# CLS token and embedding bias as one row, spread by TensorE; bias columns on another queue; pair 1's queries and keys packed

## The diff under test

The CLS token and the embedding bias come as one row of 384 floats, first on ScalarE's queue. TensorE multiplies it by a column of ones, which puts it on all partitions in the bank `q_ps`, and VectorE copies it to `rows`. The bias columns and the scale, 5 floats per partition, are fetched over GpSimd's queue. `pa` is gone. The bias transposes stand ahead of embedding 1. VectorE takes the CLS statistics and norm ahead of pair 0's, and the parity mask behind them. GpSimd packs the weights ahead of the slot powers and the late masks. Pair 1 uses the packed form.

```diff
--- before.py
+++ after.py
@@ -82,7 +82,11 @@
 
 
         wt = sb("wt", [128, PC, D])
-        pa = sb("pa", [128, width(FIELDS_A)])
+
+        rows_in = sb("rows_in", [1, 2 * D])
+        rows = sb("rows", [128, 2 * D])
+        ones = sb("ones", [1, 128])
+        cols = sb("cols", [128, 2 * KC + 1])
         pb = sb("pb", [DC + 1, width(FIELDS_B)])
 
 
@@ -91,13 +95,13 @@
         pd = sb("pd", [128, width(FIELDS_D)])
 
         def field(name):
-            for tile, fields in ((pa, FIELDS_A), (pb, FIELDS_B), (pc, FIELDS_C), (pd, FIELDS_D)):
+            for tile, fields in ((pb, FIELDS_B), (pc, FIELDS_C), (pd, FIELDS_D)):
                 if name in offsets(fields):
                     a, n = offsets(fields)[name]
                     return tile[:, a:a + n]
 
-        cls_in, b_tok, b_o, b_v = field("cls"), field("btok"), field("bo"), field("bv")
-        b_q, b_k, slot_scale = field("bq"), field("bk"), field("scale")
+        cls_in, b_tok, b_o, b_v = rows[:, 0:D], rows[:, D:2 * D], field("bo"), field("bv")
+        b_q, b_k, slot_scale = cols[:, 0:KC], cols[:, KC:2 * KC], cols[:, 2 * KC:2 * KC + 1]
         w_q = field("wq").rearrange("p (k n) -> p k n", k=KC)
         w_k = field("wk").rearrange("p (k n) -> p k n", k=KC)
         w_v = field("wv").rearrange("p (k n) -> p k n", k=KC)
@@ -210,7 +214,8 @@
         def logits_bank(p):
             return o_ps if p == PAIRS - 2 else q_ps
 
-        in_next, in_a, in_b, in_c, in_d = (sem(n) for n in ("in_next", "in_a", "in_b", "in_c", "in_d"))
+        in_next, in_rows, in_cols, in_b, in_c, in_d, rows_spread, rows_ready = (
+            sem(n) for n in ("in_next", "in_rows", "in_cols", "in_b", "in_c", "in_d", "rows_spread", "rows_ready"))
         in_first, in_wt = [sem("in_first_0"), sem("in_first_1")], [sem("in_wt_0"), sem("in_wt_1")]
         const_a, idle_ready, ones_ready, zeros_ready = (
             sem(n) for n in ("const_a", "idle_ready", "ones_ready", "zeros_ready"))
@@ -267,7 +272,7 @@
 
         CUT, LATE_CUT = 2, 3
 
-        PACKED = 2
+        PACKED = 1
         WAIT_INPUTS, WAIT_COPY, WAIT_NORM2, WAIT_DISP = 15, 4, 14, 3
         IDENT, POWERS, GROUP_MASK, CAUSAL, BLOCKS, EXPERT_MASK, CONSTANTS = 2, 5, 8, 12, 15, 18, 23
         LN1_STEPS, LN2_STEPS = 4, 6
@@ -338,6 +343,7 @@
                 then(pool.affine_select(out=tile, in_=tile, compare_op=compare, fill=fill, base=base,
                                         pattern=pattern, channel_multiplier=channel))
 
+            pool.dma_start(cols[:, :], pack_a[:, 2 * D:2 * D + 2 * KC + 1]).then_inc(in_cols, 16)
             then(pool.memset(ident[:, :], 0.0))
             keep(ident[:, :], ALU.not_equal, 1.0, 0, [[-1, 128]], 1)
             then(pool.memset(powers[:, 0:1], -0.5))
@@ -356,11 +362,12 @@
                      [[0, KC], [0, 2], [-1, NPATCH]], 1)
             assert made[0] == CAUSAL
 
-
-            then(pool.memset(block_mask[:, :, :], 0.0))
-            for b in range(2):
-                then(pool.memset(block_mask[64 * b:64 * b + 64, b, :], 1.0))
-            assert made[0] == BLOCKS
+            def image_mask():
+
+                then(pool.memset(block_mask[:, :, :], 0.0))
+                for b in range(2):
+                    then(pool.memset(block_mask[64 * b:64 * b + 64, b, :], 1.0))
+                assert made[0] == BLOCKS
 
             def late_masks():
                 then(pool.memset(expert_mask[:, :], 1.0))
@@ -427,12 +434,13 @@
                     pool.wait_ge(cls_step, CLS["xn"])
                 pool.tensor_tensor(relative_of(p)[:, :], xn[p % 2][:, :], cls_xn[:, :], ALU.subtract).then_inc(xrel_ready, 1)
 
+            power(c_rstd[:, 1:2], c_rstd[:, 0:1], powers[:, 0:1], cls_step, CLS["var_eps"])
             norm1_power(0)
-            power(c_rstd[:, 1:2], c_rstd[:, 0:1], powers[:, 0:1], cls_step, CLS["var_eps"])
             norm1_power(1)
+            pack_weights()
+            image_mask()
+            power(slot_ss[:, :, :], slot_ss[:, :, :], halves[:, :, :], slot_step, 2)
             late_masks()
-            power(slot_ss[:, :, :], slot_ss[:, :, :], halves[:, :, :], slot_step, 2)
-            pack_weights()
             norm1_power(2)
             residual(0)
             power(c2_s[:, 2:4], c2_s[:, 0:2], powers[:, 1:3], cls_step, CLS["norm2_3"])
@@ -469,8 +477,13 @@
                 for _ in range(n):
                     mm(bank[:, 0:2 * 128], idle[:, 0:128], idle[:, :], start=True, stop=True)
 
+            def spread_rows():
+                pe.wait_ge(in_rows, 16)
+                pe.wait_ge(ones_ready, 1)
+                mm(q_ps[:, 0:2 * D], ones[:, :], rows_in[:, :], start=True, stop=True).then_inc(rows_spread, 1)
+
             def turn_biases():
-                pe.wait_ge(in_a, 16)
+                pe.wait_ge(in_cols, 16)
                 for i, bias in enumerate((b_q, b_k)):
                     for m in range(KC):
                         at = i * D + m * DC
@@ -795,10 +808,11 @@
 
             pe.wait_ge(idle_ready, 1)
             keep_clock(WAIT_INPUTS, k_ps)
+            spread_rows()
             embedding(0, t_ps, True)
-            embedding(1, o_ps)
             pe.wait_ge(const_a, IDENT)
             turn_biases()
+            embedding(1, o_ps)
             turn_norm1(0, t_ps)
             keep_clock(WAIT_COPY, q_ps)
             pe.wait_ge(bias_rows, 1)
@@ -812,7 +826,7 @@
             values(0)
             masks(0)
             scores(0)
-            queries_and_keys(1)
+            packed_queries_and_keys(1)
             cls_turned(cls_vb, "v_turned")
             embedding(2, t_ps)
             turn_probs(0)
@@ -887,7 +901,8 @@
             dve.memset(idle[:, :], 0.0).then_inc(idle_ready, 1)
             dve.memset(ln1_t[0][DC:DC + 1, 1, :], 1.0)
             dve.memset(ln1_t[1][DC:DC + 1, 1, :], 1.0)
-            dve.memset(cls_ln_t[DC:DC + 1, 1, :], 1.0).then_inc(ones_ready, 1)
+            dve.memset(cls_ln_t[DC:DC + 1, 1, :], 1.0)
+            dve.memset(ones[:, :], 1.0).then_inc(ones_ready, 1)
             dve.memset(var_scale[:, 0:1], 1.0)
             dve.memset(var_scale[:, 1:2], float(D))
             dve.memset(var_shift[:, 0:1], LN_EPS)
@@ -986,6 +1001,7 @@
                 dve.wait_ge(slot_step, 4)
                 dve.reciprocal(slot_inv[:, :, :], slot_ss[:, :, :]).then_inc(slot_step, 1)
                 dve.wait_ge(slot_step, 5)
+                dve.wait_ge(in_cols, 16)
                 dve.tensor_scalar(slot_inv[:, :, :], slot_inv[:, :, :], slot_scale[0:DC], None, ALU.mult)\
                    .then_inc(slot_inv_ready, 1)
                 dve.wait_ge(slot_inv_ready, 1)
@@ -1207,12 +1223,14 @@
                 dve.wait_ge(y_done, n)
                 dve.tensor_tensor(h_all[:, p, :], y_bank[p][:, 0:D], h_all[:, p, :], ALU.add).then_inc(y_ready, 1)
 
+            dve.wait_ge(rows_spread, 1)
+            dve.tensor_copy(rows[:, :], q_ps[:, 0:2 * D]).then_inc(rows_ready, 1)
+            dve.wait_ge(rows_ready, 1)
+            cls_statistics()
+            norm1_statistics(0, t_ps)
+            cls_norm()
+            norm1(0)
             parity_mask()
-            dve.wait_ge(in_a, 16)
-            norm1_statistics(0, t_ps)
-            cls_statistics()
-            norm1(0)
-            cls_norm()
             norm1_statistics(1, o_ps)
             norm1(1)
             slot_squares()
@@ -1221,6 +1239,7 @@
             largest_scores(0)
             subtract_largest(0, 0)
             subtract_largest(0, 1)
+            queries_behind_keys(1)
             slot_directions()
             norm1_statistics(2, t_ps)
             cls_output()
@@ -1279,9 +1298,9 @@
 
         @block.scalar
         def _(act):
+            act.dma_start(rows_in[:, :], pack_a[0:1, 0:2 * D]).then_inc(in_rows, 16)
             for i, part in enumerate(PC_PARTS):
                 act.dma_start(xt_first[:, part, :], xt[0, :, part, :]).then_inc(in_first[i], 16)
-            act.dma_start(pa[:, :], pack_a).then_inc(in_a, 16)
 
             def load_table(function, into):
                 act.wait_ge(idle_ready, 1)
```

## The computation

```python
h = patchify(x) @ tok_W + tok_b                        # (16, 64, 192), 768 pixels per patch
h = concatenate([broadcast(cls_tok), h], axis=1)       # (16, 65, 192)
a = layernorm(h)
q, k, v = a @ Wq + bq, a @ Wk + bk, a @ Wv + bv        # 12 heads of 16
w = softmax(where(causal, q @ k.T, -inf) / 4)
h = h + (w @ v) @ Wo + bo
n = layernorm(h); xn = n / (|n| + 1e-6)
sp = slots / (|slots| + 1e-6) * scale
logits = xn @ sp                                       # 8 experts x 4 slots
D, C = softmax(logits over tokens), softmax(logits over slots)
Y = gelu((D.T @ xn) @ W_down + b_down) @ W_up + b_up
h = h + C @ Y
```

## The kernel as it stood

| | |
|---|---|
| time, median of 2 runs | 105.31 us (105.3 to 105.33) |
| the profiled execution: its own time | 105.81 us |
| the profiled execution: its span | 104.1 us |
| TensorE matmuls (PE) busy | 95.7 us, 92% |
| VectorE (DVE) busy | 76.4 us, 73% |
| ScalarE (ACT) busy | 53.5 us, 51% |
| GpSimd (POOL) busy | 34.7 us, 33% |
| chain that ended last | PE 70%, DVE 9%, DMA 4% |

### Profiler output for the unedited kernel

How to read it: one execution, slowest core, us unless ns; L and a number is a source line. 1 busy time by engine, 2 the same in 40 slices (tenths; PEclk the granted TensorE clock), 3 DMA queues, 4 the chain that set the end, 5 groups by cost and what they waited for, 6 DMA issues and landing times.

```text
span 104.1 us, 3305 instructions
## 1 busy us (share of the span) xinstructions
PE 95.7 (92%) x1240; PEld 82.3 (79%) x1240; DVE 76.4 (73%) x278; ACT 53.5 (51%) x170; POOL 34.7 (33%) x75
## 2 busy tenths in 40 slices
PE   5799998999699999999999999999989599799990
PEld 3499796998497979989998998999877388488740
DVE  5503844857998798898878889887998786787441
ACT  1400352372239437645944864594681749668630
POOL 5700469405604612460461246046122002900000
PEclk9999999999999999999999999999999999999999
DMA  2999510004002300320050031000000000000053
GB/s 68 334 344 302 185 72 6 0 0 151 9 0 33 124 0 3 85 76 0 0 157 0 3 113 44 0 0 6 0 3 6 0 0 6 0 3 0 8 191 114
DMA packets 2608, 6.37 MB, mean 61 GB/s; under 512 B 304, under 2 KB 1088, under 8 KB 2592
## 3 DMA queue, kind: packets, MB, share of 16 engines
q1 hardware_dynamic: 2128, 5.56, 16.7%
q10 hardware_dynamic: 464, 0.60, 1.7%
HBM read 5.36 MB, written 0.80 MB: 59 GB/s over the span
## 4 chain that ended last, share of the span: by engine, by line
PE 70%; DVE 9%; issue 7%; DMA 4%; ACT 3%; POOL 3%; DVEq 0%; POOLq 0%; ACTq 0%
PE t_ps L553 13%; PE k_ps L465 6%; PE k_ps L567 6%; PE s_ps L612 4%; PE s_ps L600 4%; PE o_ps L465 4%; DMA xt_first<-xt 4%; PE q_ps L465 4%; PE o_ps L625 3%; PE o_ps L460 3%; PE s_ps L586 2%; DVE s_max L1005 2%; PE w_ps L465 2%; PE q_ps L661 2%; PE s_ps L792 2%
## 5 line engine op out<-in xcount | busy, mean ns | idle before, releaser
L378 POOL TENSOR_TENSOR ln_s<-ln_s,powers 128x2 f32<-128x2 f32 x8 | 5.7, 713 | 28.5 <-DVE ln_s L931 28.5
L553 PE MATMUL t_ps<-wt,xt_next 128*128 128x192 f32 x72 | 12.7, 326 | 0.0
L553 PEld LDWEIGHTS t_ps<-wt,xt_next 128*128 128x128 f32 x72 | 11.6, 190 | 0.0
L378 POOL TENSOR_TENSOR ln_rstd<-ln_rstd,powers 128x1 f32<-128x1 f32 x8 | 4.4, 550 | 18.0 <-DVE ln_rstd L1047 18.0
L1340 ACT ACTIVATE probs<-s_sub 128x260 f32<-128x260 f32 (+1 forms) x16 | 8.4, 528 | 3.6 <-DVE s_sub L1011 3.4
L1011 DVE TENSOR_TENSOR s_sub<-s_ps,s_max 128x260 f32<-128x260 f32 (+1 forms) x16 | 8.6, 554 | 0.1
L1005 DVE TENSOR_REDUCE s_max<-s_ps 128x12 f32<-128x780 f32 x8 | 7.7, 968 | 0.7 <-PE s_ps L600 0.7
L612 PE MATMUL s_ps<-ident,probs 128*128 128x128 f32 x48 | 6.9, 277 | 0.7 <-ACT probs L1340 0.7
L1353 ACT ACTIVATE probs_t<-s_ps 128x256 f32<-128x256 f32 (+2 forms) x14 | 6.8, 485 | 1.3 <-PE s_ps L612 1.2
L567 PE MATMUL k_ps<-pb,ln_t 96*64 96x96 f32 x128 | 7.1, 253 | 0.4 <-ACT k_heads L1330 0.4
L567 PEld LDWEIGHTS k_ps<-pb,ln_t 96*64 96x64 f32 x128 | 5.5, 136 | 1.9 <-issue 1.3
(11 more groups left out here) (275 smaller groups left out, 242.5 us busy)
## 6 DMA issues: line engine op xcount, KB each, us to landing
xt_next<-xt SPq DMA_DIRECT2D x7, 384.0 KB, 3.0
pc<-pack_c SPq DMA_DIRECT2D x1, 769.0 KB, 9.7
wt<-wtok SPq DMA_DIRECT2D x2, 288.0 KB, 4.4
pb<-pack_b SPq DMA_DIRECT2D x1, 432.0 KB, 8.8
xt_first<-xt ACTq DMA_DIRECT2D x2, 192.0 KB, 4.7
out_tok<-h_all SPq DMA_DIRECT2D x1, 384.0 KB, 2.3
out_tok<-h_all SPq DMA_DIRECT2D x2, 192.0 KB, 2.4
pa<-pack_a ACTq DMA_DIRECT2D x1, 194.5 KB, 7.7
```

Of the source, the lines that this page charges most:

```text
L378: pool.tensor_tensor(dst, src, exponents, ALU.pow).then_inc(step, 1)
L553: last = mm(bank[:, 0:D], x[:, c, :], wt[:, c, :], start=c == 0, stop=c == PC - 1)
```

## A guess before measuring

TensorE was taken to bound the kernel, almost without a break after the first embedding. A start gaining 0.0 to 0.1 us, packing's 0.4 us and a four-in-ten case of about 1 us stood behind 104.7 us, range 103.4 to 105.3.

## On the chip

Change in run time: +2.6%.

| | before | after |
|---|---|---|
| time, median | 105.49 us (105.29 to 106.16, 10 runs) | 108.79 us (107.58 to 110.28, 11 runs) |
| ratio, 95% interval | | 1.0261 (1.0217 to 1.0305): slower |
| the profiled execution: its own time | 105.81 us | 108.0 us |
| the profiled execution: its span | 104.1 us | 106.3 us |
| chain that ended last | PE 70%, DVE 9%, DMA 4% | PE 63%, DVE 12%, DMA 7% |

What follows compares the result with a forecast made beforehand.

Steps and rivals of the forecast that it cites:

- The first image transfer issued one issue later: Opening, ScalarE's queue: a cost named without its own size, within a start put at 0.0 to 0.1 us gained.
- The spread matmul: Opening, TensorE: the new 384-column matmul costs 0.69 us at half rate, just filling the 0.71 us gap before embedding 0.
- Packing pair 1: Pair 1's queries and keys on TensorE: 1.51 us for 2.00, saving 0.49 us, of which 0.4 us reaches the end.
- The second case: Opening: gap filled, TensorE's clock rises before 9.1 us; about 1 us arrives, giving 103.8 us; chance four in ten.
- Taking away the constant tile of 194.5 KB: Opening, VectorE's wait until 9.45 us: removing the tile frees almost nothing, as the embedding ended only 0.1 us before.
- The way named for a slower end: Opening: spread matmul or late row delays the first embedding 0.7 us, VectorE copies eat packing's gain; 106.0 us.

## Looking back

### Why the prediction was wrong

The forecast was 104.7 us, a small gain; measured were 108.79 us after 105.49, ratio 1.0261 (1.0217 to 1.0305).

The main cause: the 1.5 KB row stands ahead of the first image pair on ScalarE's queue. It puts off the images' issue by 0.5 us, and their second half then lands at 9.4 us instead of 6.2, because the transfers on SyncE's queue are served meanwhile, as holding three of them back shows. TensorE stops in the middle of embedding 0, which ends at 11.84 us instead of 9.34. Shown by four runs: the row put ahead in the old kernel, unused, cost 3.6% (109.25 us); delaying the images by 0.56 us with no transfer ahead cost 3.3% (109.29 us); the changed kernel with the row on SyncE's queue instead, behind the embedding's weights, was 1.3% faster than before (103.77 us beside 105.19); and with the row left first but three of SyncE's transfers held back until the images were in, it took 105.44 us beside 105.67, so the loss was gone. Fetching the bias columns over ScalarE's queue in place of GpSimd's changed nothing (108.61 us).

Point by point:

- "The first image transfer issued one issue later" was one of the terms of the opening, which was put at 0.0 to 0.1 us gained in all; the later issue was taken to cost next to nothing. This is the step that failed. The issue was indeed 0.5 us later. But from 2 to 10 us the DMA engines were busy 0.92 to 1.11 of the time (by windows of 2 us), so a later issue isn't a later landing by the same amount: it is a lost place among transfers of 192 to 769 KB. The price was 3.2 us of landing, and 2.5 us at the end of embedding 0. What could have been read beforehand is that share: the trace of before had it at 0.99 to 1.09 from 5 to 9 us, and the landing of pair 1's image (7.3 us) and of the attention weights (8.8 us) told how long the line was. Part of the 3.2 us may be a lower rate: from 2 to 10 us the DMA engines moved 317 and 333 GB/s in two profiles of the old opening, and 294 to 303 GB/s in the four with late images. Why is open.
- The Trainium skill, DMA: Bandwidth & Descriptors, in Queues, rings and completion order, says that each DMA engine goes round robin between the queues that it has work for, a packet at a time. The landings fit it, and show no more than that: the weights on SyncE's queue landed after 3.2 us instead of 4.4 once the images had come too late for the first turn. The order of the packets inside one engine is inferred.
- The spread matmul, which puts the row on all partitions, was sized 0.69 us at half rate, as two embedding steps. Its row is two instructions of 384 columns, and an embedding step of 4.11 / 12 us is one instruction of 192, so it is four steps, 1.37 us; measured, embedding 0 began 1.58 us behind its start at half rate (4.45 to 6.03 us). It didn't fill the 0.71 us gap but overran it, and put the start of embedding 0 from 5.23 to 6.03 us. In the changed kernel this was hidden behind the late images.
- Packing pair 1 was put at 0.49 us on TensorE and 0.4 us at the end. Alone it measured 0.2 us, with an interval from 0.55 us faster to 0.2 us slower. The profiles say up to 0.7 us: from the scores of pair 0 (17.98 us before, 20.84 after, 17.03 with packing alone) to the end of the span it is 86.1 us before, 85.5 after and 85.4 with packing alone. The size stays open. On TensorE the saving was 0.39 us; VectorE's two copies and the slot directions behind them now lie on the chain of waits.
- The second case, given four in ten, was that with the 0.71 us gap ahead of embedding 0 filled, TensorE's clock rises sooner from half rate (1.2 GHz) to full (2.4 GHz). It isn't borne out. In the changed kernel's profile TensorE was busy from 1.14 to 8.32 us without a break and still at half rate (first half of embedding 0: 2.29 us, at full rate 1.21). With only the columns moved to another queue, the gap was filled as well and TensorE was at full rate by the first half (1.24 us). And it was so in the old opening too, gap and all: embedding 0 took 4.11 us in one profile of it and 2.42 us in another. So the rate in the opening differs between executions. The Trainium skill, TensorE: Matmul & The Clock Gate, Part 1, says that the number of slow matmuls at kernel start varies from run to run; the traces here agree.
- Taking away the constant tile of 194.5 KB was put at almost nothing, as the tile landed only 0.1 us after the embedding ended. That holds at half rate. With the embedding at full rate, in the profile of packing alone, it ended at 7.28 us and VectorE waited for the tile until 8.50; in the changed kernel with the row on SyncE's queue, also at full rate, VectorE began at 7.96. What the change can gain thus hangs on the rate of the opening, which the forecast didn't tie to this term.
- The way named for a slower end, a late row or a long spread matmul holding up the first embedding by 0.7 us, looked at the wrong transfer. The row was in time: TensorE took it up straight behind its idle matmuls, at 4.45 us. It was the images behind it that were late.

The account in the profiled pair: embedding 0 ends 2.50 us later; up to the scores of pair 0 it is 2.86 us, as embedding 1 still ran partly at half rate (2.59 us for 2.14); after that 0.7 us come back; the span is 2.2 us longer.

Other executions of the changed kernel probably took another path to a like end. Of the eight that the ratio rests on, the profiled one and two more have a mean granted clock of 0.996 to 1.0 over the span (107.7 to 108.4 us), and five have 0.968 (107.58 to 109.19 us). The same 0.968 stands in the profile with the unused row ahead, where TensorE ran the first half of embedding 0 at full rate, stopped for 3.30 us and came back at half rate. That the five went the same way is inferred; none of them was profiled.

### What to carry to other kernels

While the DMA engines are full, the price of a later issue is the place in the line that it loses, and neither the half microsecond nor the size of the transfer ahead tells it. In this case it paid to put the operands of the first matmul at the head of each queue, and the small transfer, even of 1.5 KB, behind them. The other handle is to issue later what is needed later: holding three bulk transfers until the first images were in brought the changed kernel from 108.79 to 105.44 us. And before costing an operation from another one's rows, count instructions and columns in both.

### What the runs showed of the hardware

- A 0.5 us later issue made a 192 KB transfer land 3.2 us later, with the DMA engines at a busy share near 1.
- With the unused row ahead, TensorE was at full rate at 5.13 us and idle from 6.34. Its granted clock was 0.99 from 7 to 8 us and 0.50 (1.2 GHz) from 8 to 14.5 us, though it worked without a break from 9.64: the second half of embedding 0 took 2.26 us for 1.21 and embedding 1 3.66 us for 2.14. A stop for data in the opening thus cost a second time, 2.6 us here.
- In the opening microseconds the granted clock is shown as 1.00 though matmuls run at half rate (4.11 us for embedding 0 with a shown clock of 1.00). There the duration of like matmuls tells the rate, and the clock's row doesn't.
- Two matmul instructions of 384 columns with a single row as contraction took 0.91 us at full and 1.65 us at half rate, 5.1 and 4.8 times what one instruction of 192 columns and 128 rows took (2.14 / 12 and 4.11 / 12 us), where the columns alone make four. The short contraction saved nothing.
